# Adding a bias to rows on GpSimd in four instructions of 256 columns instead of one of 1024

## What was changed

Both feed-forwards have the same loop on Pool. One instruction added b2, broadcast over the four rows, to 1024 columns of `xres`. Now there are four instructions, one for each row of 256 columns; the last raises the semaphore. `rows(b, i, c)` is row c of block i of batch b.

```diff
@@ feed_forward("B"), gpsimd @@
                         pool.wait_ge(ln.normalised[b], START + (n0 + i + 2) * CH)
-                        nc.gpsimd.tensor_tensor(rows(b, i, 0, CH).rearrange("p (n d) -> p n d", d=D),
-                                                rows(b, i, 0, CH).rearrange("p (n d) -> p n d", d=D),
-                                                b2_sb[:, None, :].to_broadcast([P, CH, D]),
-                                                ALU.add).then_inc(b2_added[b], 1)
+                        for c in range(CH):
+                            last = nc.gpsimd.tensor_tensor(rows(b, i, c), rows(b, i, c), b2_sb[:, :], ALU.add)
+                        last.then_inc(b2_added[b], 1)
```

## What the kernel has to compute

```python
def _L0_ffn_ref(x, W1, b1, W2, b2):
    h = jnp.einsum('bsd,fd->bsf', x, _ternary(W1)) + b1
    h = jax.nn.gelu(h, approximate=False)
    out = jnp.einsum('bsf,df->bsd', h, _ternary(W2)) + b2
    return out
x = x + _L0_attn_a_ref(_layernorm(x), gamma, w_qkva)    # gated scan
x = x + _L0_ffn_ref(_layernorm(x), W1, b1, W2, b2)      # stage B
x = x + _L0_attn_b_ref(_layernorm(x), W_q, W_k, W_v, W_o)
x = x + _L0_ffn_ref(_layernorm(x), W1, b1, W2, b2)      # stage D
return x
```

## Where the time went without the edit

| what | value |
| --- | --- |
| median of 3 runs | 1020.37 us (1017.95 to 1020.54) |
| time of the profiled execution | 1019.7 us |
| its span | 1018.0 us |
| PE busy | 986.6 us (97%) |
| DVE busy | 619.3 us (61%) |
| ACT busy | 490.4 us (48%) |
| Pool busy | 105.6 us (10%) |
| PE's share of the chain that ended last | 91% |

### Profiler output for the unedited kernel

One profiled execution on the slowest core, in us unless ns is written; L12 is line 12 of the kernel. 1 busy time (PEld: TensorE's weight loads), 2 busy tenths in 40 slices (PEclk: granted clock), 3 DMA queues, 4 the chain that ended last, 5 costly groups with the idle time before them and its releaser, 6 DMA issues.

```text
span 1018.0 us, 41711 instructions
## 1 busy us (share of the span) xinstructions
PE 986.6 (97%) x18990; PEld 892.7 (88%) x18990; DVE 619.3 (61%) x1312; ACT 490.4 (48%) x941; POOL 105.6 (10%) x130
## 2 busy tenths in 40 slices
PE   8999899999999999999999999999999999989988
PEld 7888799998899988998999889989999887879977
DVE  6888877763456536545555465554654666568763
ACT  5676776643343444432443344334343444546753
POOL 2461221220000000000000000000000000022220
PEclk9999999999999999999999999999999999999999
DMA  9432212233323424433333333332342345232321
GB/s 318 142 74 83 80 47 83 83 125 126 107 91 126 145 86 139 136 107 106 128 127 107 127 127 106 125 130 85 128 148 86 127 149 167 65 104 83 104 74 52
DMA packets 76576, 115.82 MB, mean 114 GB/s; under 512 B 8816, under 2 KB 63472, under 8 KB 75376
## 3 DMA queue, kind: packets, MB, share of 16 engines
q1 hardware_dynamic: 76128, 113.15, 33.6%
q10 hardware_dynamic: 272, 0.00, 0.0%
HBM read 60.17 MB, written 52.95 MB: 111 GB/s over the span
## 4 chain that ended last, share of the span: by engine, by line
PE 91%; DVE 4%; DMA 2%; issue 1%; ACT 1%; SPq 1%; POOL 0%; POOLq 0%; DVEq 0%; ACTq 0%
PE bank L256 7%; PE bank L257 6%; PE bank L258 6%; PE bank L1254 6%; PE bank L1280 6%; PE bank L1265 5%; PE bank L1244 3%; PE bank L1314 3%; PE bank L1291 3%; PE bank L1302 3%; PE bank L855 3%; PE bank L857 3%; PE bank L1246 3%; PE bank L1245 3%; PE bank L1316 3%; PE bank L1315 3%
## 5 line engine op out<-in xcount | busy, mean ns | idle before, releaser
L1515 ACT COPY qt<-bank 128x512 f32<-128x512 f32 x64 | 37.6, 587 | 153.2 <-PE bank L258 153.2
L1655 DVE STREAM_TRANSPOSE k<-kt 128x512 f32<-128x512 f32 x64 | 43.4, 697 | 105.2 <-ACT kt L1510 55.6
L1676 DVE TENSOR_TENSOR state_s<-bank,state_s 128x256 f32<-128x256 f32 x124 | 46.8, 420 | 72.5 <-ACT ut L1528 70.5
L1510 ACT COPY kt<-bank 128x512 f32<-128x512 f32 x64 | 37.6, 587 | 109.7 <-PE bank L258 109.7
L1314 PE MATMUL bank<-wo_hi,ot_hi 128*128 128x256 f32 x256 | 74.9, 293 | 2.1 <-issue 1.5
L256 PE MATMUL bank<-ln_xhi,wq_hi 128*128 128x256 f32 x256 | 75.5, 295 | 0.3 <-issue 0.3
L256 PE MATMUL bank<-ln_xhi,wk_hi 128*128 128x256 f32 x256 | 75.1, 293 | 0.0
L257 PE MATMUL bank<-ln_xlo,wk_hi 128*128 128x256 f32 x256 | 72.0, 281 | 0.9 <-issue 0.9
L257 PE MATMUL bank<-ln_xlo,wq_hi 128*128 128x256 f32 x256 | 72.3, 283 | 0.0
L258 PE MATMUL bank<-ln_xhi,wq_lo 128*128 128x256 f32 x256 | 72.3, 282 | 0.0
L258 PE MATMUL bank<-ln_xhi,wk_lo 128*128 128x256 f32 x256 | 71.7, 280 | 0.0
(11 more groups left out here) (169 smaller groups left out, 2843.5 us busy)
## 6 DMA issues: line engine op xcount, KB each, us to landing
k_rows_scratch<-k SPq DMA_DIRECT2D x32, 512.0 KB, 2.9
k<-k_rows_scratch SPq DMA_DIRECT2D x128, 128.0 KB, 2.9
u_rows_scratch<-sc_and_k SPq DMA_DIRECT2D x31, 512.0 KB, 3.4
landed<-u_rows_scratch SPq DMA_DIRECT2D x124, 128.0 KB, 3.0
ln_xn<-x_rows_scratch SPq DMA_DIRECT2D x88, 128.0 KB, 2.9
x_rows_scratch<-B_turned SPq DMA_DIRECT2D x8, 512.0 KB, 2.6
x_rows_scratch<-C_turned SPq DMA_DIRECT2D x8, 512.0 KB, 4.4
out_dram<-xres SPq DMA_DIRECT2D x16, 256.0 KB, 3.0
```

## Forecast, written ahead of the run

TensorE was taken as the limit through both feed-forwards. Removing about 3.0 us of waiting and 1.5 us of low clock, less 0.1 us for other rounds, gave 1020.4 - 4.4 = 1016.0 us, range 1013.6 to 1019.6.

## Timing with the edit

Run time stayed within half a per cent, down by 0.47%.

The kernel after takes 1014.35 us (median of 6 runs, 1012.94 to 1015.70), the kernel before beside it 1018.87 us (6 runs). The ratio is 0.9953, with a 95% interval of 0.9941 to 0.9966: by the ratio about 4.8 us less (3.5 to 6.0), by the two medians 4.5 us. The forecast was 4.4 us.

What follows compares the result with a forecast made beforehand.

Steps and rivals of the forecast that it cites:

- Pool's time does not count: Both feed-forwards: nobody waits for adding b2, so Pool's longer work, about 3.0 us for four pieces, costs nothing on Pool alone.
- VectorE is held for one Pool instruction and gets a turn between two: Near the end, the ln_xlo subtractions seem held until a Pool instruction is over, taking 5.61 us instead of 1.28.
- The end of the pair: With 0.75 us pieces, the two ln_xlo subtractions end near 971.05 us, just when TensorE runs dry.
- The size of the gain: Near the end, 4.5 us of waiting and low clock removed, less 0.1 us for other rounds: 4.4 us.
- The wait: TensorE's 2.98 us wait for the second ln_xlo subtraction, from 971.19 us, goes away: about 3.0 us.
- The low clock: The 4 us after TensorE's wait, at a granted clock of 0.62, return to full speed: 1.5 us.
- The cost in other rounds: In other rounds the last piece may delay the subtraction pair by up to 0.75 us; 0.1 us taken in all.
- the rival's condition: Pool's pieces give VectorE no turn; a 9 us run holds the subtractions until 975 us: 1022 us, chance 0.05 slower.

## Looking back

### Why the prediction was right, and which of its terms were off

**The main cause.** Before the change Pool ran three additions of b2 back to back near the end of the second feed-forward, 2.4 us each, and VectorE's two subtractions for `ln_xlo`, both of whose operands lie in SBUF, came up in the middle of them. They took 2.87 and 2.82 us, against 0.68 us for one that meets no addition, so each was held for about 2.2 us, most of one addition, and the pair took 5.61 us instead of 1.28. TensorE waited 2.98 us for it, and then worked for some 4 us partly at the lower of its two clock levels. With pieces of 256 columns the pair took 2.07 us, TensorE did not wait, and the stretch from the start of Pool's run to the end became 4.87 us shorter. The measured ratio was 0.9953 (0.9941 to 0.9966). With no addition split at all, but the last two moved behind the subtractions, the time fell as far (0.9955). With only the last block's two additions split it did too (0.9945).

**Pool's time does not count: right.** Four pieces were put at 3.0 us and took 2.83; Pool's additions grew by 46.1 - 38.8 = 7.3 us in all and the kernel became faster. No engine waited for an addition of b2 in either trace.

**VectorE is held for one Pool instruction and gets a turn between two: right.** The forecast read it from one place in one trace. The runs show it by its parts. With only the very last addition split, the first subtraction was still held by a whole addition and the second by a piece: 3.99 us for the pair, 1.36 us of waiting. With all three in pieces, neither was held for more than a piece. That the broadcast operand of the long instruction had no part in it was shown by pieces that kept it: again 2.07 us, ratio 0.9960. The Trainium skill, "SBUF — State Buffer", section "SBUF: two separate sides", says that VectorE and GpSimd have one pair of SBUF ports in common, an exclusive lock held for a whole instruction, which a VectorE operation with two SBUF inputs needs. The trace agrees: 5.61 us for the pair against 1.27 where Pool was idle. It agrees on the other side too: before the change a subtraction with one operand in PSUM started at 966.10 us, inside an addition that ran from 966.05 to 968.45, and took its usual 0.69 us.

**The end of the pair: right in kind, too late by 0.5 us.** The forecast let each subtraction wait for most of a piece, ending just when TensorE runs dry. Counted from its start the pair took 2.07 us where the forecast had 2.55, and TensorE had 0.46 us to spare. The spare time was worth nothing: with the pair at 1.27, 2.07 or 2.34 us the rest of the kernel took the same (47.08 to 47.14 us).

**The size of the gain: 4.4 us forecast, about 4.8 measured (3.5 to 6.0).** The forecast of 1016.0 us started from 1020.4, a median of three runs; over six runs the kernel before takes 1018.87 us and the kernel after 1014.35, so it is the difference of 4.4 us that can be judged. The wait was taken from the trace, 2.98 us, and is gone. The low clock was put at 4 x 0.38 = 1.5 us, from a granted clock of 0.62 in one window of 4 us; the next window, at 0.96, adds 4 x 0.04 = 0.16 us and was left out. The stretch became 4.87 us shorter, some 0.2 us more than the three together. TensorE's rows before the change show where these lie:

```profile
970.91 0.27 PE L1357 MATMUL bank<-wv_hi,D_lo_w 128*128 128x256 f32 x1
...
974.50 0.39 PE L1339 MATMUL bank<-ln_xlo,D_w1t 128*128 128x512 f32 x1
...
974.97 0.63 PE L1339 MATMUL bank<-ln_xlo,D_w1t 128*128 128x512 f32 x1
975.40 0.63 PE L1338 MATMUL bank<-ln_xhi,D_w1t 128*128 128x512 f32 x1
```

Matmuls overlap in the trace: without a wait the next one starts 0.12 us after the start of that at 970.91, at 971.03 us. It started at 974.17, that is 3.14 us late and not 2.98, and its successor came 0.33 us behind it instead of 0.23. Eight matmuls 0.43 us apart instead of 0.23 are another 1.6 us. The sum is 3.14 + 0.10 + 1.6 = 4.84 us. The split into wait and clock is borne out by the kernels that still wait 1.08 to 1.36 us: their stretches are 48.44 to 48.70 us, that is 47.1 plus 1.3 to 1.6, which is the wait and the same 0.2 to 0.3 us, and the granted clock behind the wait is 1.00.

**The cost in other rounds: none that the traces show.** The forecast took 0.1 us for pairs that the last piece delays, by up to 0.75 us each. The delay was 0.25 us a pair (1.53 against 1.28), and TensorE had no new wait for it. The rounds kept their pace: from one of Pool's additions to the next it was 14.92 us before (951.13 to 966.05) and 14.91 us after (949.21 to 964.12), and from the first to the last addition of the first feed-forward 101.45 us in both traces. The term should have been zero; 0.1 us is too little for the times to tell. TensorE's one other wait for these subtractions in the second feed-forward, 4.3 us near 905 us before and 4.4 us after, is not touched by the change: no addition is in execution while that pair runs.

**Not slower: the rival's condition was absent.** The forecast's way to a slower kernel, 1022 us, was that Pool's pieces follow each other without giving VectorE a turn. The twelve pieces took 9.30 us, about the 9 us supposed, but VectorE got its turns within them.

**What neither the forecast nor the first expectations saw: how narrow the coincidence was.** Before the change the first of the three additions ended at 968.45 us and the first subtraction came up at 968.50. Splitting that one addition, so that it ended 0.4 us later and after the subtraction had come up, gave a ratio of 0.9965, with the two long additions behind it left as they were. A delay on Pool gave 3.46 of the 4.87 us in the stretch from Pool's run to the end.

### What to carry to other kernels

An engine that is 10% busy and for which nobody waits can still cost time: look at which long instructions of Pool lie in execution where VectorE works on two SBUF operands, and whether the chain passes there. A duration of VectorE far above the usual one of the same line, ending some 0.5 us after a Pool instruction has ended, is the sign: here 2.87 us from 968.50 instead of 0.68, with Pool's instruction over at about 970.8. Shorter Pool instructions or one wait that moves them behind the subtraction cure it equally; what was gained here is the wait of the engine that sets the end, and what its clock lost behind that wait, and no more.

### What the hardware showed that was not expected

- The order in which two instructions come up decides a whole instruction's length: 0.05 us too late cost the first subtraction about 2.2 us (2.87 us instead of the usual 0.68), with Pool's next addition already queued. In return Pool's next instruction waits for the subtraction: one addition of 1024 columns took 2.78 us in its place instead of 2.41.
- TensorE's granted clock fell behind a wait of 2.98 us (eight matmuls 0.43 us apart instead of 0.23, the lower of the two levels, 1.2 and 2.4 GHz) and did not fall behind waits of 1.08, 1.09 and 1.36 us. A wait shortened by 1.6 to 1.9 us thus gave 3.25 to 3.5 us in the stretch, and taking away the remaining 1.1 to 1.4 us gave only 1.3 to 1.6 us more.
- Transposes of 128x512 with input and output in SBUF were not held by Pool's additions: before the change a pair started at 966.71 us and was over after 1.30 us, while the addition that began at 966.05 ran until 968.45. A single input in SBUF is thus not what holds VectorE; the subtractions that were held have two.
